# Normalised x by ScalarE, two queues for the first stacks, logits by token, scatters placed anew, last sums in quarters

## The diff under test

- ScalarE computes the normalised values of x (new stage `lnA`) from the reciprocal deviation and a new vector of minus mean times it; VectorE did this in `lnN`.
- The rows of no token ("idle rows") are built in `token_rows` in two halves and stored in two halves; VectorE's first half (`idle0`) stands behind the weights' maximum and split, and the loads of x for tiles 2 to 7 wait for the weights and no longer for the first idle store.
- For the first tile, the second copies of the high parts are issued by GpSimd's queue.
- Router logits are computed with tokens on partitions, so the transposes (`gB`) go; ScalarE adds the 1.
- The scatters of tile 6's last two chunks are in GpSimd's last attention list; 16 scatters are left, placed from pair 10 on, three in two pairs or so; routing stages of the last tile, the tables and the pad rows stand some pairs earlier.
- The sums of the last tile are in four units of one chunk (128 tokens) where they were in two of two.
- Orders within the lists of "both", "late" and "last" shift by a few places.

```diff
+        "front": ["lnG", "wqk", "lnA", "xTs", "q0", "q1", "k0", "qs0", "k1", "qs1", "ks0", "ks1", "wvo", "lnG2", "vs0", "vs1", "sl0n", "su0n", "kts0", "kts1", "lnA2"],
+        "first": ["xTs", "sl1", "su1", "q0", "q1", "qs0", "k0", "qs1", "sl2", "k1", "ks0", "ah0", "ks1", "vs0", "su2", "vs1", "sl3", "ah1", "su3", "lnG2", "kts0", "kts1", "sl0n", "su0n", "ah2", "lnA2"],
...
+        "front": ["lnS", "lnN", "wmax", "wqk", "xTs", "idle0", "wscale", "qe0", "qe1", "qs0", "qs1", "ke0", "ke1", "ks0", "ks1", "wvo", "lnS2", "lnN2", "vs1", "vs0", "sl0n", "su0n", "kts0", "kts1"],
+        "first": ["xTs", "sl1", "su1", "idle1", "qe0", "at0", "qs0", "qe1", "ss0", "qs1", "ke0", "router0", "sl2", "ss1", "ks0", "ke1", "lnS2", "ks1", "po0", "at1", "su2", "vs0", "sl3", "vs1", "su3", "ss2", "po1", "at2", "kts0", "kts1", "lnN2", "ss3", "sl0n", "po2", "at3", "su0n"],
...
-        "last": ["d2m", "d3m", "d0p", "d1p"],
+        "last": ["d2m", "d3m", "d0p", "d1p", "d2p", "d3p"],
     },
 }
 
-LATER = {-1: ["cnt0", "gG0", "gN0"], 0: ["gA0"], 1: ["gT1", "gS1"], 2: ["gT2", "gS2"], 3: ["gR0", "gL0"], 4: ["gB0", "r0"], 5: ["r1"],
-         6: ["r2"], 7: ["r3"], 8: ["r4"], 9: ["r5"], 10: ["gC0", "r6", "r7"], 11: ["r8"], 12: ["r9"], 13: ["pads0"], 14: ["tb0"],
-         15: ["tb1"], 16: ["tb2"], 17: ["of0"], 18: ["tw0"], 19: ["of1"]}
-
-LEFT = JT // 2 * TOPK
-for _n in range(2 * JT * TOPK - LEFT):
-    LATER.setdefault(_n, []).append(f"d{_n}")
+LATER = {-1: ["cnt0", "gG0", "gN0"], 0: ["gA0"], 1: ["gT1", "gS1"], 2: ["gT2", "gS2"], 3: ["gR0", "gL0"], 4: ["r0", "r1"],
+         5: ["r2", "r3"], 6: ["r4", "r5"], 7: ["gC0", "r6", "r7"], 8: ["r8"], 9: ["r9"], 10: ["pads0"], 11: ["tb0"],
+         12: ["tb1"], 13: ["tb2"], 14: ["of0"], 15: ["tw0"], 16: ["of1"]}
+for _n in range(JT * TOPK):
+    LATER.setdefault(10 + _n * 3 // 2, []).append(f"d{_n}")
...
+    def stack(eng, i, part, parts, par, dst, done=None):
+
+        for half in range(2):
+            eng.dma_start(dst[64 * half + i * HD:64 * half + (i + 1) * HD, :, :].rearrange("d (x k) t -> d x (k t)", x=HX),
+                          parts[part][half * HX * HD:(half + 1) * HX * HD, :, :].rearrange("p k t -> p (k t)")
+                          ).then_inc(done or s_stk[par], 16)
+
...
+            stack(sp_, 0, 0, qT, par, q_stack[par])
+            if f:
+
+                stack(sp_, 2, 0, qT, par, q_stack[par])
             sp_.wait_ge(s_qlo, f * 2 + 2)
-            stack(1, 1, qT, par, q_stack[par])
...
-        sp_.wait_ge(s_fill, 1)
-        sp_.dma_start(xg[0:IDLE, :].rearrange("(s p) w -> p s w", p=P), pad_rows).then_inc(s_dm, 16)
+
+        sp_.wait_ge(s_w, 64)
         for t in range(2, NT):
             load(t)
-        for f in range(NT):
+        for half in range(2):
+            sp_.wait_ge(s_fill, half + 1)
+            sp_.dma_start(xg[half * IDLE // 2:(half + 1) * IDLE // 2, :].rearrange("(s p) w -> p s w", p=P), idle_rows).then_inc(s_dm, 16)
+            tile(half, half)
+        for f in range(2, NT):
             tile(f, f % 2)
...
+        pool.memset(unit[:, :], 1.0).then_inc(s_init, 1)
...
-        pool.memset(fp[:, :], -1.0).then_inc(s_num, 1)
+        pool.memset(rows[:, :, :, :], -1.0).then_inc(s_num, 1)
...
+        pool.wait_ge(s_hi, 2)
+        stack(pool, 2, 0, qT, 0, q_stack[0], s_stk0)
+        pool.wait_ge(s_hi, 4)
+        stack(pool, 1, 0, kT, 0, k_stack[0], s_stk0)
...
+        def lnA(phase, t, f, n, name):
+            act.wait_ge(s_r1, f + 1)
+
+            act.wait_ge(s_xh, 2 * f)
+            for j in range(JT):
+                i = act.activation(xn[:, j, :], x_c[:, f * JT + j, :], ACT.Identity, bias=n1[:, 2, j:j + 1], scale=rstd1[:, j:j + 1])
+            i.then_inc(s_xn, 1)
...
+            if f == 0:
+
+                act.wait_ge(s_dm, 32)
...
-            act.activation(lgT[:, :], b_m[bank][0:NE, :], ACT.Exp, scale=-1.0).then_inc(s_lt, 1)
+            if f:
+
+                act.wait_ge(s_sel, f)
+            act.activation(elg[:, 0, :], b_m[bank][:, 0:JT * NE], ACT.Exp, scale=-1.0).then_inc(s_mf[bank], 1)
+            act.wait_ge(s_mf[bank], u + 1)
+            act.activation(elg[:, 1, :], elg[:, 0, :], ACT.Identity, bias=unit[:, 0:1]).then_inc(s_lb, 1)
...
             chain(dve.scalar_tensor_tensor(rstd1[:, :], n1[:, 2, :], 1.5, n1[:, 1, :], ALU.add, ALU.mult))
-
-            dve.wait_ge(s_xh, 2 * f)
-            for j in range(JT):
-                i = dve.tensor_scalar(xn[:, j, :], x_c[:, f * JT + j, :], mv1[:, j, 0:1], rstd1[:, j:j + 1],
-                                      ALU.subtract, ALU.mult)
-            i.then_inc(s_xn, 1)
+            dve.scalar_tensor_tensor(n1[:, 2, :], mv1[:, :, 0], -1.0, rstd1[:, :], ALU.mult, ALU.mult).then_inc(s_r1, 1)
...
-        def idle(*_):
-            dve.wait_ge(s_num, NUMBERS)
-            chain(dve.tensor_copy(consts[:, :], numbers))
-            dve.tensor_copy(pad_rows[:, :, D], idle_id)
-            dve.tensor_copy(pad_rows[:, :, D + 2 * TOPK], idle_to).then_inc(s_fill, 1)
+        def idle(phase, t, f, n, name):
+            if n == 0:
+                dve.wait_ge(s_num, NUMBERS)
+                chain(dve.tensor_copy(consts[:, :], numbers))
+            else:
+
+                dve.wait_ge(s_dm, 16)
+            half = slice(n * NE // 2, (n + 1) * NE // 2)
+            dve.tensor_copy(idle_rows[:, :, D], idle_id[:, half])
...
-            bank, u = turn(phase, t, name.replace("r0", "gR0"))
             if f == 0:
                 dve.wait_ge(s_load, 64)
             dve.wait_ge(s_lb, f + 1)
-            dve.tensor_scalar(sig[:, :], b_m[bank][:, 0:JT * NE], 1.0, None, ALU.add).then_inc(s_mf[bank], 1)
-            dve.wait_ge(s_mf[bank], u + 1)
-            chain(dve.reciprocal(sig[:, :], sig[:, :]))
+            chain(dve.reciprocal(sig[:, :], elg[:, 1, :]))
             chain(dve.tensor_tensor(tokens(ch), tokens(sig), bias[:, :].unsqueeze(1).to_broadcast([P, JT, NE]), ALU.add))
...
-            for k in range(KD):
-                i = pe.matmul(b_m[bank][0:NE, :], r_raw[:, k, :], x2T[:, k, :], start=(k == 0), stop=(k == KD - 1))
+            for j in range(JT):
+                for k in range(KD):
+                    i = pe.matmul(b_m[bank][:, j * NE:(j + 1) * NE], x2T[:, k, j * C:(j + 1) * C], r_raw[:, k, :],
+                                  start=(k == 0), stop=(k == KD - 1))
             i.then_inc(s_mr[bank], 1)
-
-        def gB(phase, t, f, n, name):
-            bank, u = turn(phase, t, name.replace("gB", "gR"))
-            pe.wait_ge(s_lt, f + 1)
-            for j in range(JT):
-                i = pe.transpose(b_m[bank][:, j * NE:(j + 1) * NE], lgT[:, j * C:(j + 1) * C], ident[0:NE, 0:NE])
-            i.then_inc(s_lb, 1)
...
-NU = 2 * NT
 CU = JT // 2
 
-PADS = list(range(14, 14 + NE))
-
-
-COMPLETE = {2 * tiles_: (tiles_ * TT * TOPK // P + NE) // 2 for tiles_ in (EARLIEST, EARLY, EARLY + 1, NT)}
+UNITS = [(u * CU, CU) for u in range(2 * (NT - 1))] + [(c, 1) for c in range(NC - JT, NC)]
+NU = len(UNITS)
+
+PADS = list(range(12, 12 + NE))
+
+
+COMPLETE = {2 * begin: (end * TT * TOPK // P + NE) // 2
...
+        c, n = UNITS[u]
+        eng.dma_start(yt[u % NYT][:, 0:n, :], y4[c * P * TOPK:(c + n) * P * TOPK, :].rearrange("(j p k) d -> p j (k d)", p=P, k=TOPK)
                       ).then_inc(s_yt[u % NYT], 16)
```

More of the change, by code:

```diff
@@ L137 @@
         "late": ["d2m", "d3m", "d0p", "d1p"],
-        "last": ["d2m", "d3m", "d0p", "d1p"],
+        "last": ["d2m", "d3m", "d0p", "d1p", "d2p", "d3p"],
     },
 }
-LATER = {-1: ["cnt0", "gG0", "gN0"], 0: ["gA0"], 1: ["gT1", "gS1"], 2: ["gT2", "gS2"], 3: ["gR0", "gL0"], 4: ["gB0", "r0"], 5: ["r1"],
-         6: ["r2"], 7: ["r3"], 8: ["r4"], 9: ["r5"], 10: ["gC0", "r6", "r7"], 11: ["r8"], 12: ["r9"], 13: ["pads0"], 14: ["tb0"],
-         15: ["tb1"], 16: ["tb2"], 17: ["of0"], 18: ["tw0"], 19: ["of1"]}
-LEFT = JT // 2 * TOPK
-for _n in range(2 * JT * TOPK - LEFT):
-    LATER.setdefault(_n, []).append(f"d{_n}")
+LATER = {-1: ["cnt0", "gG0", "gN0"], 0: ["gA0"], 1: ["gT1", "gS1"], 2: ["gT2", "gS2"], 3: ["gR0", "gL0"], 4: ["r0", "r1"],
[3 more added lines that the diff above has]
+    LATER.setdefault(10 + _n * 3 // 2, []).append(f"d{_n}")
 END_TURNS = {"gT1a": 0, "gT0a": 0, "gT2b": 1, "gT0b": 1, "gR0": 2, "gC0": 3, "tw0": 4}
-FRONT_KINDS = ("router", "idle", "wqk", "wmax", "wscale", "wvo", "lnS", "lnG", "lnN", "xT", "xTs", "q", "k", "qe", "ke", "qs", "ks", "v", "vs", "kt", "kts")
+FRONT_KINDS = ("router", "idle", "wqk", "wmax", "wscale", "wvo", "lnS", "lnG", "lnN", "lnA", "xT", "xTs", "q", "k", "qe", "ke", "qs", "ks", "v", "vs", "kt", "kts")
 BANK_KINDS = ("xT", "gT", "q", "k", "v", "kt", "aT", "pr", "gR", "gC", "tw")
@@ L160, in split_name @@
     n = int(body[len(kind):] or 0)
-    if kind in ("lnS", "lnG", "lnN") and n == 2:
+    if kind in ("lnS", "lnG", "lnN", "lnA") and n == 2:
         return kind, n, 2
@@ L201, in build @@
         fp = sb("front_parts", [P, NE * RW], F32)
-        pad_rows = fp[:, :].rearrange("p (e w) -> p e w", w=RW)
```

(98 more changed lines are left out.)

## The program it belongs to

```python
def layer(x, Wq, Wk, Wv, Wo, gate_weight, e_bias, gate_proj, up_proj, down_proj):
    x = x + attention(layernorm(x))              # l = 4096, D = 256
    return x + ffn(layernorm(x))

# attention: q = elu(xn @ Wq.T) + 1, k = elu(xn @ Wk.T) + 1, v = xn @ Wv.T; for each chunk of 128:
scores = einsum("bhcd,bhsd->bhcs", qb, kb) * tril
num = einsum("bhcd,bhde->bhce", qb, S) + einsum("bhcs,bhse->bhce", scores, vb)
den = einsum("bhcd,bhd->bhc", qb, z) + scores.sum(-1)
out = num / den[..., None] + 1e-12               # then @ Wo.T
S = S + einsum("bhsd,bhse->bhde", kb, vb)
z = z + kb.sum(axis=2)

# ffn: scores = sigmoid(xn @ gate_weight.T); 2 of 4 groups, then 4 of 16 experts by scores + e_bias
act = silu(xn @ gate_proj[e].T) * (xn @ up_proj[e].T)
y = sum over the four experts of weight * (act @ down_proj[e].T)
```

## Baseline

| What | us |
|---|---|
| Time, median of 3 runs | 670.06 (669.21 to 673.12) |
| The profiled execution's own time | 672.74 |
| Its span | 670.9 |
| First projection product (L1088) begins | 24.39 |
| First score product (L1122) begins | 48.42 |
| First gate and up product (L1575) of the chain of waits, near | 387.56 |
| Last results are in SBUF, additions begin | 662.90 |
| Busy: TensorE, VectorE, ScalarE, GpSimd | 554.4, 464.9, 335.2, 284.4 |

### One profiled run, no edit

The page is one execution under the profiler, slowest core; times in us unless marked ns, Lnnn a source line. Parts: engine busy times, 40 slices in busy tenths (PEclk is TensorE's granted clock), DMA queues, the critical chain, the costliest instruction groups (busy, mean ns, idle before and its releaser), DMA issues.

```text
span 670.9 us, 15217 instructions
## 1 busy us (share of the span) xinstructions
PE 554.4 (83%) x4691; PEld 429.6 (64%) x4691; DVE 464.9 (69%) x1560; ACT 335.2 (50%) x704; POOL 284.4 (42%) x299
## 2 busy tenths in 40 slices
PE   0539799798897988979987599989999999989860
PEld 0436666565665656656664487867778888867750
DVE  1656889998899989998799644666333333387784
ACT  1327467385373854737444166534455555544430
POOL 4000000063370632706226546367777665655550
PEclk9968899899898998989988579989999999999995
DMA  5970606045070450804575445557776656999955
GB/s 150 318 95 5 92 2 94 3 112 116 35 182 14 107 121 35 180 15 116 112 285 224 132 112 156 149 160 210 218 220 203 177 161 180 362 360 383 395 191 203
DMA packets 63517, 107.09 MB, mean 160 GB/s; under 512 B 10320, under 2 KB 42448, under 8 KB 63440
## 3 DMA queue, kind: packets, MB, share of 16 engines
q1 hardware_dynamic: 42640, 62.23, 34.7%
q0 software_dynamic: 13056, 36.46, 16.4%
q10 hardware_dynamic: 7744, 7.44, 3.2%
HBM read 48.48 MB, written 45.02 MB: 139 GB/s over the span
## 4 chain that ended last, share of the span: by engine, by line
PE 47%; DVE 24%; issue 10%; ACT 9%; POOL 5%; DMA 4%; SPq 1%; ACTq 0%; POOLq 0%; DVEq 0%
PE gate_up L1575 13%; PE y L1592 6%; PE misc L1088 4%; PE misc L1099 3%; PE misc L1555 3%; DVE sc_lo L763 3%; PE scores L1122 3%; POOL expert_results L1417 2%; PE misc L1181 2%; PE num L1162 2%; DMA expert_results<-q_stack,target 2%; PE misc L1199 2%; ACT token_rows L606 2%; PE scores L1129 2%; PE act_T L1584 2%
## 5 line engine op out<-in xcount | busy, mean ns | idle before, releaser
L496 POOL DMA_INDIRECT rows_by_expert<-token_rows,row_index x128 | 129.8, 1014 | 271.2 <-DVE token_rows L924 234.6
L1417 POOL DMA_INDIRECT expert_results<-q_stack,target x144 | 143.4, 996 | 83.8 <-ACT q_stack L1439 50.8
L1575 PE MATMUL gate_up<-we,bT 128*128 x576 | 152.8, 389 | 1.4 <-ACT bT L1425 1.1
L1575 PEld LDWEIGHTS gate_up<-we,bT 128*128 128x128 f32 x576 | 104.5, 195 | 18.0 <-issue 7.1
L763 DVE SCALAR_TENSOR_TENSOR sc_lo<-scores,sc_hi 128x512 f16<-128x512 f32 x128 | 81.9, 683 | 12.6 <-ACT sc_hi L585 12.0
L1592 PE MATMUL y<-we,actT 128*128 x288 | 76.3, 388 | 13.6 <-DVE actT L1507 9.8
L585 ACT ACTIVATE sc_hi<-scores 128x512 f16<-128x512 f32 x128 | 68.9, 605 | 35.5 <-PE scores L1129 34.8
L1439 ACT ACTIVATE q_stack<-y,weight_target 128x256 f32<-128x256 f32 x144 | 60.4, 470 | 46.7 <-DMA expert_results<-q_stack,target 20.7
L1500 DVE TENSOR_TENSOR act<-silu,gate_up 128x256 f32<-128x256 f32 x72 | 30.3, 421 | 66.1 <-ACT silu L1431 66.1
L1425 ACT ACTIVATE bT<-misc 128x512 f32<-128x512 f32 x72 | 42.9, 597 | 63.9 <-PE misc L1555 59.7
L1592 PEld LDWEIGHTS y<-we,actT 128*128 128x128 f32 x288 | 52.9, 190 | 28.2 <-issue 21.8
(11 more groups left out here) (233 smaller groups left out, 1096.1 us busy)
## 6 DMA issues: line engine op xcount, KB each, us to landing
front_parts<-rows_by_expert SPq DMA_DIRECT2D x144, 134.0 KB
results<-expert_results SPq DMA_DIRECT2D x16, 1024.0 KB, 8.1
we<-wexp SPq DMA_DIRECT2D x16, 384.0 KB, 4.7
x_all<-x SPq DMA_DIRECT2D x8, 512.0 KB, 9.2
q_stack<-qT_hi SPq DMA_DIRECT2D x32, 128.0 KB
k_stack<-kT_hi SPq DMA_DIRECT2D x32, 128.0 KB
out<-x_all ACTq DMA_DIRECT2D x16, 256.0 KB, 4.8
expert_results<-q_stack,target POOLq DMA_INDIRECT x144
```

What stands on the lines that cost most here:

```text
L496: pool.indirect_dma_start(out=xg[:, :], out_offset=bass.IndirectOffsetOnAxis(ap=idx[:, f % 2, j * TOPK + k:j * TOPK + k + 1], axis=0), in_ ...
L1417: pool.indirect_dma_start(out=y4[:, :], out_offset=bass.IndirectOffsetOnAxis(ap=ids[n % NEXT][:, h, :], axis=0), in_=yb[n % NYB][:, h, :], ...
L1575: i = pe.matmul(out, xT[n % NXT][:, k, h * P:(h + 1) * P], w, start=(k == 0), stop=(k == KD - 1))
```

## Expected

The prediction took VectorE to bound the start and tiles, with stack copies also at the start, and GpSimd's scatters the expert part. Gains of 10, 5, 4 and 1.5 us sum to 20.5 us, giving 649.5 us; predicted 650, range 638 to 662.

## Measured

The kernel now needs 3.7% less time.

The kernel now takes 645.86 us (median of 4 runs, 644.12 to 646.74) against 669.81 us: a ratio of 0.9632 with a 95% interval of 0.9599 to 0.9664. The span of its profiled execution is 644.1 us, 26.8 us less than the 670.9 us of the profile before. The timed runs differ by 24.0 us: the profiled execution of the kernel before, at 672.74 us, is 2.9 us over its median, so differences of the two profiles together overstate the gain by about 3 us.

The account below looks back on a forecast made before the run.

Parts of the forecast that it names:

- the start: Start of the kernel: earlier first projection, four stack copies on a second queue, later idle rows, earlier loads; 10 us gained.
- the tiles: Seven overlapped tiles: VectorE, the busiest engine, loses net 1.7 us, TensorE pays 1 us; net 0.7 us each, 5 us.
- the expert part: Expert part: eight of 24 leftover scatters move ahead, 10 us of GpSimd's work, of which 4 us on the path.
- The first projection starts about 5 us earlier: Start: VectorE converts GpSimd's number patterns after normalising x and the weights' maximum; first projection about 5 us earlier.
- A second queue saves 2.5 us of issue, and lighter traffic 2.5 us of landing: Start, twelve stack copies: four go to a second queue, half the idle rows come later; 2.5 us issue, 2.5 us landing.
- TensorE was charged 1 us a tile: Overlapped tiles: logits need sixteen short records with own weights for four of 595 ns, four transposes vanish; 1 us more.
- End: Last results load and eight additions: in quarters, additions start on less data and the final store halves; 1.5 us gained.
- The way to the other side: Tiles: weight loads cost TensorE 3 us, ScalarE delays score copies 2 us each; late GpSimd copies eat start's gain; 672 us.

## Review

### Why the prediction held, and which of its steps did not

The forecast was 650 us (638 to 662) and the kernel takes 645.86 us. That the total came so close is in part luck: the start was put 5 to 6 us too high, the tiles some 9 us and the expert part 3.5 us too low.

**The main cause of the measured gain, shown.** Two things make nearly all of it. First, the six overlapped tiles between the first and the last took 234.8 us in place of 248.7. Three parts of the change do that together: the normalised values went from VectorE to ScalarE, the logits are computed with tokens on partitions, and the stages stand in new orders. With all three undone at once the kernel took 658.24 us, 12.4 us more, and its tiles 41.4 to 41.7 us, as those of before. Second, in the expert part GpSimd no longer stands behind scatter targets that are not ready: in the kernel before, with its sixteen last scatters placed four pairs later and nothing else changed, the time fell by 9.5 us, from 669.21 to 659.68. The changed kernel keeps some 7 us of that, as it pays 3 us elsewhere in this part.

**Start: forecast 10 us, measured 4 to 5 us; two steps missed.**
- "The first projection starts about 5 us earlier": it starts 8.3 us earlier (16.1 against 24.39), because VectorE no longer waits for GpSimd's number patterns. But the next step, the scales of q and k, needs GpSimd's reduction over partitions. The operands of this were ready at 12.9 us, and it ran at 22.74 us, against 23.08 us before. The forecast did not have this bound: before, it coincided with VectorE's own lateness (operands at 22.9 us), so the row looked like a wait for VectorE. The first score product came 4.8 us earlier (43.59 against 48.42).
- "A second queue saves 2.5 us of issue, and lighter traffic 2.5 us of landing": the first came and was lost again, the second was a misreading. The forecast took the last copy's 7.50 us as spent behind the idle rows and six loads of x. Those rows had landed at 25.69 us and the last load at 34.13 us, and the first copy was issued at 33.72 us, so the copies waited for each other. With four of them issued by GpSimd the issues took 4.9 us in place of 7.2, and the last copy landed 9.74 us after its issue in place of 7.50. From first issue to last landing of the twelve it was 14.7 us with one queue and 14.7 us with two, and for eight us of it the DMA engines were full at 125 to 131 GB/s in both. By the Trainium skill, page "DMA: Bandwidth & Descriptors", section "Issuing engines are not separate DMA queues", the copies of all issuing engines run on the same 16 DMA engines, and a second issuer saves only the time to initiate. By that rule, the trace agrees: 2.2 us of issue were saved and nothing of the transfers, behind which the issue time was hidden. The one queue alone was not tried in the changed kernel, so this rests on the two traces.

**Tiles: forecast 5 us for seven, measured 14 us for six; the term was mis-sized.** In another profiled execution of the same attention code the six took 238.6 us in place of 234.8, so the measured 14 may as well be 10. The mechanism, VectorE's work as what a tile waits for, was right as far as it went: VectorE is busy 94% of a middle tile of 38.9 us, the chain of waits runs on it alone from 228 to 244 us of that tile (212.6 to 251.5), and with the normalised values back on it alone such a tile took 40.1 us. The sum was wrong in two terms. TensorE was charged 1 us a tile for the logits in sixteen short records, each with its own weights. They keep it busy 1.85 us a tile, where the four long ones took 1.89 us. With the old logits put back alone, the kernel took 650.58 us, 4.7 us more, and an undisturbed tile (one in which the granted clock stays at 1.00) 39.9 us against 38.9: VectorE stood 0.7 us a tile behind the transposes, a wait that the forecast did not count, and had 0.2 us more to do. So the term has the other sign: the logits by token take 1.0 us off a tile. And the new orders had no term at all; with the old ones put back alone the kernel took 650.03 us, 4.2 us more, 0.7 us in an undisturbed tile. The normalised values gave 1.1 us of such a tile, where four operations of 410 ns less one of 160 ns are 1.5. Together these are 2.8 us a tile; the middle tile went from 41.5 to 38.9, which is 2.6.

**One by one the parts look smaller than together.** With the normalised values back on VectorE alone the kernel took 646.32 us, which is no measurable loss, although four of its tiles took 40.0 to 40.1 us. The traces show a part of the reason. TensorE's granted clock falls to half, the lower of its two levels (1.2 GHz), for short stretches. In the kernel before every one of the six tiles has at least one (0.96 over each of the first five). In the changed kernel three of the first four tiles have none (1.00), and the one that has is 1.0 us longer (39.9 against 38.9); in another execution of the same attention code a tile with 0.92 took 41.4 us. With VectorE slower by 1.1 us a tile such stretches cost nothing, 40.0 us with 0.96 and 40.1 with 1.00. That VectorE is then the later of the two, and hides them, is the likely reason and was not tested by itself. The fifth tile took 42.9 us with a granted clock of 0.92, but 40.4 us with 1.00 in the other execution, so it is longer than the others without such a stretch too; with the old orders it took 39.6 us. Why was not tested.

**Expert part: forecast 4 us from eight scatters fewer, measured 7.5 us from another cause.** The forecast took GpSimd's work (37.83 of 50 us busy) as the bound, and counted scatters. What bound it was a wait: GpSimd works in the order of its list, the scatter of the last tile stood at pair 8, and its targets were ready 9.83 us later. Behind it stood the results of the pairs. Their four buffers were then full, and ScalarE, which fills them, waited 20.7 us between 436 and 500 us for result scatters to land. With all 24 scatters kept and only the last sixteen moved four pairs, pairs 13 to 27 took 51.5 us in place of 60.4, and those waits of ScalarE were gone. With the sixteen scatters of the changed kernel put one in each pair in place of two in three, GpSimd had the density of before, and pairs 10 to 27 took 61.1 us against 61.3 us: density costs nothing as long as the targets are ready. How much it slows the catching up after a wait was not separated. Against this the changed kernel pays 3.1 us in pairs 0 to 12, where the last tile's routing stands closer together: VectorE is busy 32.15 us in them in place of 26.36, and TensorE idles 2.8 us where it never idled. The kernel before with only its scatters moved did not pay it (50.6 us against 54.5), but the closer routing was not tried by itself. Pairs 0 to 27 took 102.1 us there and 104.7 us in the changed kernel, so the eight scatters fewer, on which the forecast counted, show no gain.

**End: forecast 1.5 us, measured 1.2 us**, by a load that lands in 4.77 us in place of 5.64 and additions of half the length.

**The way to the other side**, that ScalarE's four operations of 589 ns delay its score copies and TensorE pays for weights, did not come: ScalarE is busy 26.63 of 38.90 us in a tile, and the logits keep TensorE no busier than before. Its 672 us is also not the sum of its prices: 3 and 2 us in each of seven tiles are 35 us, against 12 us from VectorE's lesser work and 5.5 us from the expert part and the end, which would give about 688 us.

### What to carry to other kernels

When an engine that works in a fixed order is slow, look for its longest single wait before counting its work: one scatter that stood before its targets were ready cost 9.5 us of 669, since finished results queued behind it, and with the targets ready neither eight scatters more nor one in every pair cost anything that could be measured. Read the DMA share while copies run, and when earlier transfers landed, before giving the copies a second queue: here the share was 1.05 to 1.10, and 2.2 us less of issue changed nothing. Take an operation's price from the time that it keeps the engine busy and from who waits behind it, not from the lengths of its records: sixteen records of 263 ns kept TensorE busy for 1.85 us. And when one of two things that end a wait is moved, look for when the other would have been ready on its own, as it is the next bound.

### What the runs showed of the hardware that was not expected

- GpSimd's reduction over partitions ran at 22.3 to 23.2 us in all eight profiles, whether its operands were ready at 12.8 to 13.7 us (six of them) or at 22.8 to 22.9 us (the two with the start of before). In the changed kernel 6.92 us in which the profile shows nothing ended lie between the number patterns and the reduction, and 9.73 us before the patterns. What GpSimd does there no row shows.
- Copies within SBUF filled all 16 DMA engines (a share of 1.05 to 1.10) at 125 to 131 GB/s, where the loads of x just before went at 330 GB/s with a share of 1.04. The kernel before, the stretch just before its copies:

```profile
28.90:33.70 4.80, 2.90 (x13) 1.93 (x11) 1.68 (x3) 4.36 (x8) 0.00 (x0) 1.00 1.04 330
```

- A record of a float32 product of 128x128 by 128x16 took 263 ns, and its weight load 192 ns, but sixteen of them kept TensorE busy for only 1.85 us, as long as four records of 592 ns did (1.89 us). The kernel with the four long ones and their transposes took 4.7 us more; VectorE's wait of 0.7 us a tile behind the transposes is what its trace shows for it.
